# Attention stage rewritten: Wv and Wo as one matrix, biases in the values, x normalised in place, two mask operations, no loop, one stage fewer

**Profiler page.** The page is one execution under the profiler, slowest core; times in us unless marked ns, Lnnn a source line. Parts: engine busy times, 40 slices in busy tenths (PEclk is TensorE's granted clock), DMA queues, the critical chain, the costliest instruction groups (busy, mean ns, idle before and its releaser), DMA issues. The chain is left out here.

```text
span 2324.2 us, 33045 instructions
## 1 busy us (share of the span) xinstructions
PE 1824.6 (79%) x9420; PEld 1516.7 (65%) x9420; DVE 1479.5 (64%) x5903; ACT 874.7 (38%) x1786; POOL 706.6 (30%) x1066
## 2 busy tenths in 40 slices
PE   3444333204999899999999999999996989788875
PEld 2333333203777688888899999888885877555553
DVE  7998999885555466444444444443345778668785
ACT  2332222100333366333333332332324657455563
POOL 0010444301222276433323333323131116323332
PEclk9999666556999999999999999999998999888998
DMA  6000000000100100000000000000004113101011
GB/s 177 1 2 1 1 1 1 1 0 11 44 37 37 41 18 14 14 9 9 14 1 9 9 9 0 1 0 0 18 0 181 64 46 104 55 10 36 27 36 37
DMA packets 44672, 62.51 MB, mean 27 GB/s; under 512 B 13840, under 2 KB 33296, under 8 KB 44432
## 3 DMA queue, kind: packets, MB, share of 16 engines
q1 hardware_dynamic: 43968, 61.12, 7.8%
q10 hardware_dynamic: 592, 0.17, 0.0%
HBM read 36.11 MB, written 25.17 MB: 26 GB/s over the span
## 5 line engine op out<-in xcount | busy, mean ns | idle before, releaser
L1954 ACT ACTIVATE l_gates<-ps,biases 128x512 f32<-128x512 f32 (+1 forms) x504 | 289.3, 636 | 502.8 <-remote 488.1
L1888 PE MATMUL ps<-l_nodes_in,l_even 128*128 128x512 f32 x1392 | 319.2, 389 | 0.5 <-remote 0.4
L1888 PE MATMUL ps<-l_nodes_in,kept 128*128 128x336 f32 (+1 forms) x1280 | 299.5, 351 | 9.2 <-remote 7.4
L1888 PEld LDWEIGHTS ps<-l_nodes_in,l_even 128*128 128x128 f32 x1392 | 261.0, 188 | 55.4 <-issue 1.3
L1999 DVE TENSOR_TENSOR l_gates<-l_gates 128x512 f32<-128x512 f32 (+1 forms) x72 | 49.9, 693 | 342.9 <-ACT l_gates L1954 342.9
L1843 POOL CAST l_nodes_in<-big 128x512 fp32r (+3 forms) x142 | 101.8, 745 | 547.0 <-remote 530.2
L1888 PEld LDWEIGHTS ps<-l_nodes_in,kept 128*128 128x128 f32 x1280 | 230.3, 189 | 35.5 <-issue 12.1
L1888 PE MATMUL ps<-l_state,l_even 128*128 128x512 f32 x960 | 220.9, 389 | 0.0
L1888 PEld LDWEIGHTS ps<-l_state,l_even 128*128 128x128 f32 x960 | 180.2, 188 | 37.4
L1846 POOL TENSOR_TENSOR l_nodes_in<-big,l_nodes_in 128x512 fp32r<-128x512 f32 (+1 forms) x142 | 200.9, 1437 | 5.7
L992 PE MATMUL ps<-w,sw_xT 128*128 128x128 f32 x256 | 60.4, 430 | 134.5 <-ACT sw_xT L856 134.5
(11 more groups left out here) (533 smaller groups left out, 3991.1 us busy)
## 6 DMA issues: line engine op xcount, KB each, us to landing
x<-in_x SPq DMA_DIRECT2D x4, 2048.0 KB, 16.9
residual<-s_x SPq DMA_DIRECT2D x16, 512.0 KB, 2.6
x_late<-residual SPq DMA_DIRECT2D x16, 512.0 KB, 10.6
normed<-j_x SPq DMA_DIRECT2D x16, 512.0 KB, 2.6
x_late<-normed SPq DMA_DIRECT2D x16, 512.0 KB, 3.2
out<-a_y SPq DMA_DIRECT2D x16, 512.0 KB, 2.9
l_raw<-in_L_gnn_W SPq DMA_DIRECT2D x16, 256.0 KB, 2.7
l_raw<-in_L_gnn_W SPq DMA_DIRECT2D x4, 512.0 KB, 3.6
```

The source lines that it names most:

```text
L1888: return pe.matmul(ps[:, 4 * j + gate, 0:n], w[w_part][:, at:at + 128].bitcast(F32R), src[:, part, k, 0:n].bitcast(F32R), start=start, sto ...
L1954: act.activation(gates[:, j, gate, 0:n], ps[:, 4 * j + gate, 0:n], ACT.Tanh if gate == G else ACT.Sigmoid, bias=bias[:, gate * KD + j:gate ...
```

**Old kernel.**

| what | value |
|---|---|
| time, median of 3 | 2326.93 us |
| profiled execution | 2326.09 us, span 2324.2 us |
| mean granted TensorE clock | 0.914 |
| attention, from its first transpose to the end | 2019.1 to 2324.2 us |
| 2160 to 2200 us: TensorE, VectorE, ScalarE, GpSimd busy | 32.66, 32.05, 23.09, 12.96 of 40 us |
| 2160 to 2200 us: granted clock | 0.90 |

**Reference program.**

```python
def _L3_gnn_ref(base_features, neighbor_mask, parent_child_mask, Wq, bq, Wk, bk, Wv, bv, Wo, bo, alpha, gamma):
    x = base_features
    Q = x @ Wq + bq
    K = x @ Wk + bk
    V = x @ Wv + bv                                   # 256 -> 128
    scale = 1.0 / jnp.sqrt(jnp.asarray(K.shape[-1], x.dtype))
    scores = jnp.einsum('bnh,bmh->bnm', Q, K) * scale
    scores = scores + parent_child_mask[None] * alpha
    scores = jnp.where(neighbor_mask[None] == 0, jnp.asarray(-1000000000.0, x.dtype), scores)
    attn = jax.nn.softmax(scores, axis=-1)
    attn_out = jnp.einsum('bnm,bmh->bnh', attn, V)
    refined = attn_out @ Wo + bo + x                  # 128 -> 256
    child_sum = jnp.einsum('nm,bmd->bnd', parent_child_mask, refined)
    is_parent = (parent_child_mask.sum(axis=1) > 0).astype(x.dtype)
    delta = gamma * (child_sum - refined)
    return refined + delta * is_parent[None, :, None]

# layer 2 ends: x = _layernorm(x + L2)
x = _layernorm(x + _L3_gnn_ref(x, adj, adj, ...), axis=-1)
```

**Change tried.** V and Wo are multiplied once, at the start (wvo = Wv Wo, 256 x 256), so that the value product gives 256 columns, and attention times these values is already the refined result, in rows; the product with Wo and the move between fall away. Both biases (bv Wo + bo) are added to the values; softmax weights sum to one after the division. Layer norm 1 writes into x directly, so GpSimd has no bias addition and no copy. The mask is a product and a sum: `keep` holds the scale or 0, `scoreadd` the addend or -1e9. Attend and end are one stage; the loop is written out, and semaphores count upwards (`CountedNorm`, which other stages already use, in place of `LayerNorm`).

```diff
 # prepare: the mask's tables
             ts(m["scoreadd"][:, :], adj[:, :], alpha, None, ALU.mult).then_inc(chain, done.one())
-            ts(m["keep"][:, :], adj[:, :], 0.0, None, ALU.not_equal).then_inc(chain, done.one())
-            dve.wait_ge(chain, done.n)
-            ts(m["masked"][:, :], m["keep"][:, :], -MASKED, MASKED, ALU.mult, ALU.add).then_inc(chain, done.one())
+            ts(m["keep"][:, :], adj[:, :], 0.0, HEAD ** -0.5, ALU.not_equal, ALU.mult).then_inc(chain, done.one())
+            ts(lapT[:, :], adj[:, :], 0.0, MASKED, ALU.is_equal, ALU.mult).then_inc(chain, done.one())
+            dve.wait_ge(chain, done.n)
+            tt(m["scoreadd"][:, :], m["scoreadd"][:, :], lapT[:, :], ALU.add).then_inc(chain, done.one())
...
 # attention: where things lie in PSUM
+    R = F = ps[:, 0:2, :].rearrange("p a (b n) -> p (a b) n", b=2)
+    XT = QK = ps[:, 2:4, :]
+    T = V = ps[:, 4:6, :].rearrange("p a (b n) -> p (a b) n", b=2)
...
 # TensorE
+            def join_weights():
...
+                pe.matmul(BVO, w["bv"].to_broadcast([128, 128]), w["wo"][:, :], start=True, stop=True)
+                pe.wait_ge(wvt_moved, 1)
+                for k in range(KD):
+                    mm = pe.matmul(WVO[:, k * WIDTH:(k + 1) * WIDTH], wvT[:, k, :], w["wo"][:, :], start=True, stop=True)
...
+            def attend(g):
+                pe.wait_ge(et_moved, g + 1)
+                pe.wait_ge(v_moved, 2 * (g + 1))
+                if g:
+                    pe.wait_ge(ln2.added, g)
+                for i in range(TILES):
+                    mm = pe.matmul(R[:, i, :], eT[:, i, :], v[:, i, :], start=True, stop=True)
...
+            def project_v(g):
...
+                pe.wait_ge(ln1.added, min(g + 2, GROUPS))
...
+                for i in range(TILES):
+                    for k in range(KD):
+                        mm = pe.matmul(V[:, i, :], xT[:, k, i * TILE:(i + 1) * TILE], wvo[:, k, :],
...
+            def finish(g):
+                for i in range(0, TILES, 2):
+                    pe.wait_ge(r_moved, TILES * g + i + 2)
...
+            def turn_x3(g):
...
+                for i in range(TILES):
+                    pe.wait_ge(ln1.written, TILES * g + i + 1)
...
+            for s in range(STEPS):
+                projects, ends = 1 <= s < GROUPS + 1, 2 <= s < GROUPS + 2
+                if s < GROUPS:
+                    turn(s)
+                if s == 0:
+                    join_weights()
+                if ends:
+                    turn_e(s - 2)
+                if projects:
+                    project_qk(s - 1)
+                if ends:
+                    attend(s - 2)
+                if projects:
+                    project_v(s - 1)
+                    scores(s - 1)
+                if ends:
+                    finish(s - 2)
+                if s < GROUPS:
+                    turn_x3(s)
...
 # ScalarE
+                if projects:
+                    move_xT(s - 1)
+                if 2 <= s < GROUPS + 2:
+                    move_e(s - 2)
+                if s + 1 < GROUPS:
+                    fetch(s + 1)
...
+                if projects:
+                    move_qk(s - 1)
+                if s >= 3:
+                    norm2(s - 3)
+                if s < GROUPS:
+                    ln1.normalise(act, s, tiles_of(s))
+                if projects:
+                    exponentials(s - 1)
...
 # VectorE
+            def refine(g):
...
+                    dve.scalar_tensor_tensor(refined[:, i, :], R[:, i, :], rden[:, i:i + 1], x[:, g * TILES + i, :],
+                                             ALU.mult, ALU.add).then_inc(r_moved, 1)
...
+            def move_v(g):
...
+                for i in range(0, TILES, 2):
+                    dve.wait_ge(v_ready, 2 * g + i // 2 + 1)
+                    dve.tensor_tensor(v[:, i:i + 2, :], V[:, i:i + 2, :],
+                                      bvo[:, None, :].to_broadcast([128, 2, WIDTH]), ALU.add).then_inc(v_moved, 1)
...
+            def softmax(g):
+                dve.wait_ge(s_ready, g + 1)
+                dve.tensor_tensor(s1[:, :, :], S, m["keep"][:, None, :].to_broadcast(wide), ALU.mult).then_inc(soft, 1)
+                dve.wait_ge(soft, 4 * g + 1)
+                dve.tensor_tensor(s2[:, :, :], s1[:, :, :], m["scoreadd"][:, None, :].to_broadcast(wide),
+                                  ALU.add).then_inc(soft, 1)
...
+            for s in range(STEPS):
+                projects, ends = 1 <= s < GROUPS + 1, 2 <= s < GROUPS + 2
+                if s < GROUPS:
+                    join(s)
+                if s == 0:
+                    join_biases()
+                if ends:
+                    sums(s - 2)
+                    refine(s - 2)
+                if projects:
+                    move_v(s - 1)
+                    softmax(s - 1)
+                if ends:
+                    close(s - 2)
...
 # GpSimd
+            for s in range(STEPS):
+                if s >= 3:
+                    ln2.power(pool, s - 3)
+                if s < GROUPS:
+                    ln1.power(pool, s)
```

More of the change, by code:

```diff
@@ L1395, in _ @@
             dve.wait_ge(chain, done.n)
[L1398 to L1459, removed]
@@ L2414, in attention, with sem @@
[L2414 to L2419, removed]
+    def sem(name):
+        return ctx.semaphore("a_" + name)
@@ new lines, in attention @@
+    h, xT = sb("h", [128, KD, GROUP]), sb("xT", [128, KD, GROUP])
+    q, k_, v = sb("q", [128, GROUP]), sb("k", [128, GROUP]), sb("v", [128, TILES, WIDTH])
+    s1, s2, s3 = (sb(name, [128, TILES, NODES]) for name in ("s1", "s2", "s3"))
+    top, den, rden = sb("top", [128, TILES, 1]), sb("den", [128, TILES]), sb("rden", [128, TILES])
+    e, eT = sb("e", [128, TILES, TILE]), sb("eT", [128, TILES, TILE])
+    refined, y = sb("refined", [128, TILES, WIDTH]), sb("y", [128, TILES, WIDTH])
+    wvT, wvo, bvo = sb("wvT", [128, KD, 128]), sb("wvo", [128, KD, WIDTH]), sb("bvo", [128, WIDTH])
@@ new lines, in attention @@
+    ln1, ln2 = CountedNorm(nc, ctx, "a_ln1"), CountedNorm(nc, ctx, "a_ln2")
+    (h_moved, t_ready, xt_ready, xt_moved, q_ready, qk_moved, v_ready, v_moved, s_ready, soft, e_ready, summed,
+     et_ready, et_moved, r_ready, r_moved, f_ready, y_stored, e_cleared, wvt_ready, wvt_moved, wvo_ready, wvo_moved,
+     bvo_ready) = (
+        sem(name) for name in (
+            "h_moved", "t_ready", "xt_ready", "xt_moved", "q_ready", "qk_moved", "v_ready", "v_moved", "s_ready",
+            "soft", "e_ready", "summed", "et_ready", "et_moved", "r_ready", "r_moved", "f_ready", "y_stored",
+            "e_cleared", "wvt_ready", "wvt_moved", "wvo_ready", "wvo_moved", "bvo_ready"))
@@ L2422, in attention, with tiles_of @@
     out_v = out.rearrange("(g t a) n d -> g (a n) t d", t=TILES, a=TILE // NODES)
+    STEPS = GROUPS + 3
+    def tiles_of(g):
+        return x[:, g * TILES:(g + 1) * TILES, :]
     with nc.Block() as block:
@@ L2426, in _, with turn @@
         def _(pe):
[L2427 to L2432, removed]
+            def turn(g):
+                pe.wait_ge(h_moved, KD * (g + 1))
+                if g >= 2:
+                    pe.wait_ge(v_moved, 2 * (g - 1))
                 for k in range(KD):
@@ L2437, in turn @@
                 mm.then_inc(t_ready, 1)
[L2439 to L2444, removed]
-                for k in range(KD):
[L2446 to L2454, removed]
-                    for k in range(KD):
-                        mm = pe.matmul(dst, wt[:, k, :], xT[:, k, :], start=k == 0, stop=k == KD - 1)
-                mm.then_inc(q_ready, 1)
-            def project_v():
+            def join_weights():
+                for k in range(KD):
+                    mm = pe.transpose(WVT[:, k * 128:(k + 1) * 128], w["wv"][:, k, :], t["ident"][:, :])
+                mm.then_inc(wvt_ready, 1)
+                pe.matmul(BVO, w["bv"].to_broadcast([128, 128]), w["wo"][:, :], start=True, stop=True)
+                pe.wait_ge(wvt_moved, 1)
+                for k in range(KD):
+                    mm = pe.matmul(WVO[:, k * WIDTH:(k + 1) * WIDTH], wvT[:, k, :], w["wo"][:, :], start=True, stop=True)
+                mm.then_inc(wvo_ready, 1)
@@ new lines, in turn_e, with project_qk @@
+            def turn_e(g):
+                pe.wait_ge(e_ready, 2 * (g + 1))
+                if g:
+                    pe.wait_ge(et_moved, g)
+                for i in range(TILES):
+                    mm = pe.transpose(ET[:, i, :], e[:, i, :], t["ident"][:, :])
+                mm.then_inc(et_ready, 1)
+            def project_qk(g):
+                pe.wait_ge(xt_moved, g + 1)
+                for a, wt in enumerate((w["wq"], w["wk"])):
+                    for k in range(KD):
+                        mm = pe.matmul(QK[:, a, :], wt[:, k, :], xT[:, k, :], start=k == 0, stop=k == KD - 1)
+                    mm.then_inc(q_ready, 1)
@@ L2469, in scores @@
+            def scores(g):
+                pe.wait_ge(qk_moved, 2 * (g + 1))
+                if g:
```

(242 more changed lines are left out.)

152 lines of the change are left out of this document (33 added, 119 removed).

**Outcome.** New time over old: 0.9726, so faster.

| | before | after |
|---|---|---|
| time, median | 2327.12 us (4 runs) | 2263.11 us (4 runs, 2259.93 to 2266.45) |
| ratio, 95% interval | | 0.9726 [0.9709, 0.9742] |
| profiled execution, its span | 2326.09, 2324.2 us | 2259.93, 2257.9 us |
| attention, first transpose to the end | 305.07 us | 242.97 us |

The account below looks back on a forecast made before the run. A ring of scores, softmax, exponentials and transpose was taken to bound attention; its period falls from 16.84 to 14.2 us. 13 periods times 2.6 give 34 us, fill and drain some 5: 2327 - 39 = 2288 us, range 2275 to 2304.

Parts of the forecast that it names:

- forecast of 39 us: Whole kernel: 34 us from the steady attention periods plus some 5 us from fill and drain, 2327 - 39 = 2288 us.
- the wait and the clock: TensorE before the exponentials' transpose: 2.48 us idle vanishes; finT's product behind it goes from 3.38 to about 1.7 us.
- The softmax: VectorE in the attention loop: one softmax operation and GpSimd's work on x go, so the ring loses about 2.1 us.
- Joining the weights: At the start: joining the weights hides behind the first normalisation.
- one ring: Attention loop: scores, softmax, exponentials, transpose set the 16.84 us period; mask operations of 1.41 and 1.14 us make it long.
- paid twice: TensorE's 2.48 us idle also puts finT's product behind it at half clock, 3.38 us instead of about 1.7.
- Wait, clock and columns: Attention period: 16.84 - 2.48 (wait) - 1.7 (clock) + 0.9 (columns) = 13.6 us.
- raised 13.6 to 14.2: Attention period: TensorE's own work comes to about 14 us and some small waits stay, so 14.2 us was taken.
- 13 periods: Attention loop: 13 steady periods, each 2.6 us shorter, give 34 us.
- fill and drain: Ends of the attention pipeline: the stage that falls away shortens both together by some 5 us more.
- the columns: TensorE: value product from 1.95 to about 3.8 us, a 1.0 us product falls away, +0.9 us a period.

**Why the time fell by 64 us, and where the forecast of 39 us went wrong.**

**The main cause.** A period is the time from one transpose of the exponentials to the next. Before, it was 16.84 us in the loop, because chains of waits through the fixed lists of the engines ended within about 0.6 us of each other, and TensorE, whose own work needs less, waited in them: VectorE's softmax waited for GpSimd inside its operations (1.41 and 1.14 us instead of 0.42); ScalarE reached the exponentials only behind the second norm and the move of xT (the transposed x); and it moved q and k, for which the scores wait, only behind the first norm. The change opens all of them together: GpSimd's addition and copy are gone; ScalarE moves q and k ahead of both norms and does the exponentials last; finT and the transposes of x stand between the scores and the transposes of the exponentials on TensorE. TensorE then has no gap (40.00 of 40 us busy, granted clock 1.00 instead of 0.90), and a period is TensorE's own list: 13.49 us on average instead of 16.46, 15 times, 44.5 of the 62.1 us that attention lost. The rest are the fill (6.7 us) and the drain (10.8 us).

**Neither side is enough alone, and that is shown.** With an addition and a copy on GpSimd put back into the kernel after, starting with the scores, on a tile that nobody reads, the kernel took 2311.77 us instead of 2263.11: a period of 16.40 us. In the kernel before, GpSimd's two operations cut to one column brought only 15 us (2311.96). The second norm moved behind the exponentials brought nothing (2327.65), both of these 22.5 us (2304.59). The order of ScalarE's list alone, in both places (second norm behind the exponentials, q and k ahead of the first norm), with everything computed as before, brought 27 us (2300.42), and with GpSimd's cut too 33 us (2294.41). So what GpSimd's work costs hangs on when it falls: 48.7 us in the first of these runs, 6.0 us in the last pair.

**Right: the wait and the clock.** The forecast was that TensorE's idle time of 2.48 us before the exponentials' transposes goes, and with it the half clock behind it. Both did: no idle time, and finT 1.98 us instead of 3.38 (the forecast said about 1.7). The softmax, from its first operation to its last, fell from 4.07 to 1.86 us, 2.2 us, where the forecast had 2.1. Joining the weights hid behind the first normalisation, as forecast: that norm begins 6.8 us behind the first transposes, 7.6 before.

**Wrong in part: what made the wait, and what it cost.** The forecast put it on one ring with two mask operations of 1.41 and 1.14 us, which waited for GpSimd. They fell to 0.42 us as forecast. But with GpSimd's operations cut in the kernel before they fell as well, and the wait stayed, between 1.9 and 2.8 us in the loop: ScalarE began the exponentials directly behind the move of xT. In the kernel before it had done the same, at 2162.80 us, 0.6 us after the softmax had ended. The profile had said so before the change: the exponentials had no idle time before them, so they waited for no one but ScalarE's own list. Nor was the idle "paid twice" by the half clock there: in a step of the kernel before in which finT took 1.88 us the period was 16.80 us all the same, because the scores then waited 1.18 us for q and k. Legs that end together can't be priced by one of them; with the softmax short and the second norm out of the way, the third (the first norm ahead of q and k) held the period at 15.06 us. The forecast's sum holds for the kernel after because the change, as a whole, leaves TensorE nothing to wait for.

**Mis-sized: the period, 10.5 us.** This is the first of the two terms that failed. Wait, clock and columns gave 16.84 - 2.48 - 1.7 + 0.9 = 13.6 us, and 13.49 came. From start to start the three terms were 2.59, 1.49 and 0.78 us: the errors cancelled, so part of that closeness is luck. The forecast then raised 13.6 to 14.2, for a list of TensorE that it put at about 14, and for 0.2 us of waits that did not come. Matmul rows overlap: in the kernel after the nine rows of a period add up to 14.72 us, while from start to start they take 13.48. The value product's row lasts 3.62 us, yet the scores begin 3.55 us behind its start; the row of finT 1.98 us, with the next transposes 1.82 us behind its start. Which rows the forecast added up to 14 it does not say. Two more errors cancelled: it counted 13 periods where 15 lie between the first and the last transposes of the exponentials, and took each as 16.84 us before, where their mean is 16.46. 13 x 2.6 = 34 us, and 15 x (16.46 - 14.2) is 34 too; measured are 15 x 2.97 = 44.5 us.

**Mis-sized: fill and drain, 12.6 us.** This is the second term. The stage less was put at 5 us for both. It was 17.6. The drain fell from 28.28 to 17.44 us: 8.0 us of it between the last transposes of the exponentials and finT (12.2 us before, 4.3 after), where the last group no longer goes through the move of av, the product with Wo and a wait of 4.08 us for GpSimd's bias addition; 1.9 us because finT no longer runs at half clock behind an idle time of 6.06 us. GpSimd's length is the smaller part of it: with its operations cut to one column in the kernel before the wait was still 1.92 us and the drain 26.62 us, 1.7 us less. The fill fell from 29.97 to 23.24 us; ScalarE's order alone took it to 27.31. 10.5 + 12.6 are the 23.1 us by which attention beat the forecast.

**Right: the columns.** From start to start the values took 3.55 us instead of 1.88, and the 0.89 us product ahead of them (attention times the 128-wide V) fell away: + 0.78 us, forecast + 0.9. By itself the joined matrix costs TensorE time; that it pays by the move and the stage that it saves is argued, not isolated.

**Not isolated:** the merging of the two stages, the joined matrix, the counting semaphores and the loop written out, which share the 29.8 us that ScalarE's order and GpSimd do not explain. VectorE's gaps of 0.63 and 0.44 us before the two additions, where semaphores were cleared and waited for, are gone in the kernel after, and so is ScalarE's gap of 0.63 us at the turn of the loop, ahead of the move of xT; what that alone is worth was not tried.

**What to carry to other kernels.**

Before a wait is put on the slow instruction ahead of it, look at the idle time of every engine in that step: an engine whose next instruction starts with no idle time was held by its own list, and a shorter input does not make it start earlier. In a software pipeline the order within each engine's list decides, and the list is a circle: what stands last stands directly ahead of the next step's first. Here the second norm, which only leaves the kernel, stood last on ScalarE's list, and so ahead of the next step's move of xT and exponentials. Put such work where the engine would wait anyway, put what feeds the next engine ahead of it, and count the fill and the drain as stages of their own. Work on GpSimd that reads SBUF can hold up VectorE's operations with two inputs until it ends, even if no one waits for GpSimd; what that costs hangs on when the two meet.

**What the runs showed of the hardware.**

A VectorE operation with two inputs from SBUF that met a GpSimd operation reading SBUF ended 0.27 to 0.30 us behind that operation's end, however long it had stood: 2.29 us against an addition of 2.35 us, 1.41 us and 1.80 us against one of 2.37 us, 2.02 us against one of 2.59 us; alone it takes 0.42 us. The waiting is inside its duration in the profile, and no wait is shown. The reduction, with one input, kept its 0.42 us. The Trainium skill, page "SBUF — State Buffer", section "Who interferes with whom", states that a VectorE instruction with two SBUF inputs contends with a GpSimd instruction that reads SBUF, and that the pair of ports which the two share is an exclusive lock. These numbers agree: VectorE's operation was the second to start in each of them. In the last, GpSimd's addition had itself started 0.05 us behind another such operation of VectorE, and took 2.59 us instead of 2.37.

The granted clock did not follow from the one idle time before finT. With 2.48 us of idle time it was 0.90, with 1.87 to 2.78 us in the kernel with GpSimd cut 0.97, with 1.19 and 0.97 us in two places 1.00, and with 1.33 and 0.39 us in the kernel after with GpSimd's work back 0.91. Within one run too: the kernel before ran finT at 3.38 us behind 2.48 us of idle time and at 1.88 us behind 2.42 us, and with GpSimd's work back steps of the same idle times ran the product with wq at 3.21 or at 1.98 us. What sets these apart was not found; in each case the cost is read from the rows (a period of 17.23 or 15.53 us in the last, 16.84 or 16.80 us in the first).
